# Value products of an attention quad in two parts instead of three (attention and FFN block, 8 cores)

**Profiler page.** One profiled execution on the slowest core, in us unless ns is written; L12 is line 12 of the kernel. 1 busy time (PEld: TensorE's weight loads), 2 busy tenths in 40 slices (PEclk: granted clock), 3 DMA queues, 4 the chain that ended last, 5 costly groups with the idle time before them and its releaser, 6 DMA issues.

```text
span 92.1 us, 2423 instructions; the slowest of 8 cores (91.2 to 92.1 us)
## 1 busy us (share of the span) xinstructions
PE 85.2 (93%) x973; PEld 50.2 (55%) x973; DVE 64.0 (70%) x105; ACT 58.2 (63%) x83; POOL 35.7 (39%) x40
## 2 busy tenths in 40 slices
PE   5998999899999999999999999999999999999900
PEld 3785654584424544443445474573579646589900
DVE  2869889919999999998899856598577004471330
ACT  5011999990789999789669977993596265700000
POOL 5894000075897105999491796630000000000000
PEclk9999999999999999999999999999999999999996
DMA  1689999665005100337310056160000000000050
GB/s 49 203 214 311 224 200 147 139 237 170 4 0 190 37 7 2 114 117 280 128 52 7 0 172 229 63 231 0 7 0 2 7 0 0 0 7 0 26 188 28
DMA packets 5509, 8.73 MB, mean 95 GB/s; under 512 B 744, under 2 KB 2296, under 8 KB 5496
## 3 DMA queue, kind: packets, MB, share of 16 engines
q1 hardware_dynamic: 5064, 7.36, 23.9%
q0 software_dynamic: 432, 1.18, 8.1%
HBM read 4.46 MB, written 0.52 MB: 54 GB/s over the span
## 4 chain that ended last, share of the span: by engine, by line
PE 54%; ACT 20%; POOL 6%; issue 6%; DVE 5%; DMA 3%; ACTq 0%; POOLq 0%; DVEq 0%
PE ps_m L966 14%; PE ps_ot L984 10%; PE ps_w L804 6%; PE ps_w L812 6%; PE ps_w L860 5%; PE ps_w L906 4%; DMA x_in<-in_x 3%; PE ps_m L826 2%; PE ps_w L923 2%; ACT feat_c L524 2%; POOL amp_work L295 2%; ACT feat_t L514 2%; ACT amp_work L463 2%; PE ps_m L923 2%; DVE stats L604 2%
## 5 line engine op out<-in xcount | busy, mean ns | idle before, releaser
L555 ACT ACTIVATE probs<-ps_m 128x1024 f32<-128x1024 f32 x20 | 19.6, 1020 | 8.3 <-PE ps_m L826 8.1
L679 DVE TENSOR_REDUCE row_max<-ps_m 128x2 f32<-128x1024 f32 (+2 forms) x14 | 12.3, 908 | 0.2 <-PE ps_m L826 0.2
L966 PE MATMUL ps_m<-stacks 64*128 64x512 f16 (+3 forms) x128 | 12.1, 298 | 0.1
L837 PE MATMUL ps_ot<-still 128*128 128x256 bf16 x68 | 10.6, 315 | 1.1 <-POOL still L381 1.1
L679 DVE TENSOR_REDUCE row_max<-ps_w 128x2 f32<-128x768 f32 (+2 forms) x10 | 7.6, 794 | 4.3 <-PE ps_w L826 4.3
L984 PE MATMUL ps_ot<-probs,v_all 128*32 128x512 f32 (+3 forms) x128 | 10.1, 438 | 0.0
L837 PEld LDWEIGHTS ps_ot<-still 128*128 128x128 bf16 x68 | 7.3, 113 | 3.3 <-POOL still L381 1.1
L804 PE MATMUL ps_w<-x_hi,w_f 128*128 128x512 f16 x32 | 8.9, 380 | 0.1
L698 DVE STREAM_TRANSPOSE w_f<-ps_ot 128x512 f32<-128x512 f32 x4 | 2.8, 708 | 8.3 <-PE ps_ot L984 8.3
L966 PE MATMUL ps_m<-strips 64*128 64x512 f16 (+3 forms) x64 | 7.6, 296 | 0.0
L966 PEld LDWEIGHTS ps_m<-stacks 64*128 64x128 f16 x128 | 4.6, 94 | 3.1 <-issue 1.4
(11 more groups left out here) (130 smaller groups left out, 188.1 us busy)
## 6 DMA issues: line engine op xcount, KB each, us to landing
stacks<-cs_part SPq DMA_DIRECT2D x8, 256.0 KB, 2.5
stacks<-dot_part SPq DMA_DIRECT2D x4, 256.0 KB, 2.4
stacks<-cs_part SPq DMA_DIRECT2D x8, 128.0 KB, 2.1
x_in<-in_x SPq DMA_DIRECT2D x2, 256.0 KB, 3.2
strips<-dot_part SPq DMA_DIRECT2D x4, 128.0 KB, 2.6
out<-x_in SPq DMA_DIRECT2D x2, 256.0 KB, 2.8
w_gu<-in_w_gate POOLq DMA_DIRECT2D x1, 384.0 KB, 9.2
w_d<-in_w_down POOLq DMA_DIRECT2D x1, 384.0 KB, 11.1
```

The source lines that it names most:

```text
L555: act.activation(probs[:, q, f], m_banks(s), ACT.Exp, scale=SCORE).then_inc(exp_done, 1)
L679: ins = dve.tensor_reduce(row_max[:, j, q, qt, f % 2::2], m_banks(s)[:, :, c0:c1], AX_X, ALU.max)
L837: pe.matmul(ps_o[:, half * S // 2:(half + 1) * S // 2], still[:, 0:P], still[:], start=True, stop=True)
L966: pe.matmul(banks[:, bank, col:col + width], v[:, KEY, kt * P:(kt + 1) * P], v[:, QRY, kt * P:S], start=(half == 0 and n < 2), stop=False)
```

**Starting point.**

| what | value |
|---|---|
| time, median of 3 runs | 94.1 us (94.02 to 94.18) |
| the profiled execution's own time | 93.97 us |
| its span, slowest core (all cores) | 92.1 us (91.2 to 92.1) |
| TensorE matmul busy | 85.2 us, 93% of the span |
| VectorE busy | 64.0 us, 70% |
| ScalarE busy | 58.2 us, 63% |
| GpSimd busy | 35.7 us, 39% |
| value products (L984), matmul instructions | 10.1 us busy, 128 instructions, 438 ns mean |
| exponentials (L555), 20 instructions | 19.6 us busy, 1020 ns mean |
| score products (L966, stacks) | 12.1 us busy, 128 instructions, 298 ns mean |

**Computes.**

```python
def reference(x, Wq, Wk, Wv, Wo, Wqp, Wkp, lambda_raw, w_gate, w_up, w_down):   # x: 8 x 512 x 256, 16 heads of 16
    xn = layernorm(x)
    return x + attn(xn, ...) + ffn(xn, ...)

def attn(x):
    q, k, v = split(x @ Wq), split(x @ Wk), split(x @ Wv)
    scores_dot = einsum('bihd,bjhd->bhij', q, k) * scale
    q_phi, k_phi = pi * tanh(split(x @ Wqp)), pi * tanh(split(x @ Wkp))
    q_cos, q_sin = amp_norm(q) * cos(q_phi), amp_norm(q) * sin(q_phi)
    k_cos, k_sin = amp_norm(k) * cos(k_phi), amp_norm(k) * sin(k_phi)
    scores_phase = (q_cos . k_cos + q_sin . k_sin) * scale
    scores = scores_dot + 0.5 * tanh(lambda_raw) * scores_phase
    attn = softmax(where(causal, scores, -inf), axis=-1)
    return einsum('bhij,bjhd->bihd', attn, v).reshape(b, s, d) @ Wo

def ffn(x):
    return (silu(x @ wg.T) * (x @ wu.T)) @ wd.T      # weights are int / 127
```

**Change tried.** The parts of a quad's value products were: key tile 0 once two exponentials of the quad are done, key tiles 1 and 3 once four are done, key tile 2 once all five are done. Now key tiles 1, 3 and 2 make one part behind the fifth exponential. In `ORDER`, that one part stands where the last of the three parts stood in each quad; the middle part's step is gone. In quad 0 the fills `S:0.1.0`, `M:1.0.1` and `S:0.1.1` thus stand ahead of the products of key tiles 1 and 3; in quad 2 the fill `S:1.1.2` does; in quads 1 and 3 the order of the instructions is the same, and only the wait ahead of key tiles 1 and 3 is for another exponential. The number and shapes of matmuls are unchanged.

```diff
-    M:1.0.2 S:0.0.3 HI:1.2.1 S:0.0.4 LO:1.2.2 M:1.0.3 HI:1.1.1 PV:0.1 S:0.1.0 M:1.0.1 S:0.1.1 NS:1.0 CS:1.1.1 HH:5 PV:0.2
-    S:0.1.2 LO:1.1.2 M:1.1.2 ST:1.0 S:0.1.3 S:0.1.4 OX:0 M:1.1.4 PV:1.0 PV:1.1 PV:1.2 HL:4 M:1.1.1 S:1.0.0 S:1.0.1 M:1.1.3
-    NS:1.1 S:1.0.2 S:1.0.3 ST:1.1 HL:5 S:1.0.4 DN:0 DN:1 S:1.1.0 S:1.1.1 OX:1 PV:2.0 PV:2.1 S:1.1.2 PV:2.2 OX:2 S:1.1.3
-    S:1.1.4 PV:3.0 PV:3.1 OT:0 PV:3.2 DN:2 DN:3 OP:0.0 OX:3 OT:1 OP:1.0 Y:0 OP:0.1 OP:1.1 Y:1"""
+    M:1.0.2 S:0.0.3 HI:1.2.1 S:0.0.4 LO:1.2.2 M:1.0.3 HI:1.1.1 S:0.1.0 M:1.0.1 S:0.1.1 NS:1.0 CS:1.1.1 HH:5 PV:0.1
+    S:0.1.2 LO:1.1.2 M:1.1.2 ST:1.0 S:0.1.3 S:0.1.4 OX:0 M:1.1.4 PV:1.0 PV:1.1 HL:4 M:1.1.1 S:1.0.0 S:1.0.1 M:1.1.3
+    NS:1.1 S:1.0.2 S:1.0.3 ST:1.1 HL:5 S:1.0.4 DN:0 DN:1 S:1.1.0 S:1.1.1 OX:1 PV:2.0 S:1.1.2 PV:2.1 OX:2 S:1.1.3
+    S:1.1.4 PV:3.0 OT:0 PV:3.1 DN:2 DN:3 OP:0.0 OX:3 OT:1 OP:1.0 Y:0 OP:0.1 OP:1.1 Y:1"""
...
-PV_PARTS = [((0,), 2), ((1, 3), 4), ((2,), 5)]
+PV_PARTS = [((0,), 2), ((1, 3, 2), 5)]
...
-                                                probs[:, qd % 2, f, bank, col:col + S - kt * P], start=(kt == 0), stop=(p == 2))
-                        if p == 2:
+                                                probs[:, qd % 2, f, bank, col:col + S - kt * P], start=(kt == 0), stop=(p == len(PV_PARTS) - 1 and kt == tiles[-1]))
+                        if p == len(PV_PARTS) - 1:
                             ins.then_inc(pv_done, 1)
```

**Outcome.** Run time went up by 1.5%.

| | before | after |
|---|---|---|
| time, median of 4 runs | 94.14 us (94.02 to 94.34) | 95.53 us (95.34 to 95.66) |
| ratio after / before | | 1.015, 95% interval 1.0122 to 1.0177 |
| profiled execution, span of the slowest core | 92.1 us | 93.8 us |
| spans of all cores | 91.2 to 92.1 us | 92.9 to 93.8 us |

What follows compares the result with a forecast made beforehand. TensorE was taken to bound the kernel from about 50 us to the output projection, so idle time goes straight to the end: 0.55 - 0.2 + 0.4 = 0.75 us on 94.1; predicted 94.8 us, range 94.4 to 95.2.

Steps and rivals of the forecast that it cites:

- That TensorE bounds this stretch and every idle moment reaches the end: From about 50 us to the output projection the waits chain on TensorE almost gapless; no other engine pays idle moments.
- That quad 0 loses the wait for the reduction: Quad 0: with the 16 products moved back, the maxima fill waits for VectorE's reduction ending at 56.45, leaving TensorE idle.
- The price of that wait: Quad 0: TensorE idles about 0.55 us, from the score fill's end at about 55.9 to the reduction's end at 56.45.
- The saving: Quad 0: one seam fewer gives back 0.16 us, plus some hundredths in a fill; 0.2 us in all.
- Quad 3: Last quad: the middle part waits for the fifth exponential, ending at 79.94 instead of weights loading from 79.54; 0.4 us idle.
- Quad 1: Value products of quad 1: counted as nothing, or a tenth of a us at most.
- Quad 2: Quad 2: only two steps swap, whose inputs are long there; costs nothing.
- The way to a faster kernel: Fill's wait made up later, fewer seams give 0.2 to 0.3 us in each of two quads; about 93.9 us, faster 0.07.

**Why the prediction had the direction right and the size wrong.**

The kernel before took 94.14 us and the kernel with the value products in two parts 95.53 us, 1.4 us more. The cause is idle TensorE on a chain that runs on TensorE without slack: the middle part of the products had filled the wait for a VectorE reduction in quad 0, and in quads 1 and 3 it now waits itself for the fifth exponential. With quad 0 put back to three parts the kernel took 94.81 us, with quads 1 and 3 put back 94.80 us, each against 94.06 us for the kernel before on the same chip. In the traces the two add up: 0.78 + 0.15 + 0.48 = 1.41 us.

**That TensorE bounds this stretch and every idle moment reaches the end: right.** The stretches without a new wait took the same time in both traces (3.49 us between quads 0 and 1, 3.30 us in quad 2), and nothing was given back.

**That quad 0 loses the wait for the reduction: right in mechanism.** With only the maxima fill moved one step back, so that a score fill runs during the reduction, the kernel took 94.69 us against 94.06 us, and quad 0 fell from 7.74 to 7.08 us, with the 24 products still in one piece.

**The price of that wait: wrong, and this is the step that failed.** The prediction put 0.55 us of idle time and 0.2 us of saving, net 0.35 us; the traces show 0.97 us of idle time and 0.19 us of saving, net 0.78 us. Two rows of the timeline before show how long the score fill holds TensorE, 56.78 - 56.06 = 0.72 us from its first matmul to the next fill's:

```profile
56.06 0.61 PE L966 MATMUL ps_m<-stacks 64*128 64x512 f16 x4
...
56.78 0.38 PE L923 MATMUL ps_w<-strips 64*128 64x512 f16 x2
```

After the change the same distance is 56.84 - 55.15 = 1.69 us, 0.97 us more. Two things make up the 0.42 us between this and the 0.55 of the forecast:

- 0.25 us from the reduction's end (56.59) to the fill's first matmul (56.84). The prediction let TensorE start at once. With the repeated waits taken out the distance was 0.06 us, so about 0.2 us of it come with the five separate waits ahead of the fill. The trace of before had this hand-over in sight, one maxima fill earlier: the reduction ended at 53.92 + 0.41 = 54.33, and the next fill's first matmul stood at 54.62, 0.29 us later:

```profile
53.92 0.41 DVE L679 TENSOR_REDUCE row_max<-ps_w 128x2 f32<-128x256 f32 x1
...
54.62 0.40 PE L923 MATMUL ps_w<-strips 64*128 64x384 f16 x4
```

- 0.17 us from the score fill ahead of the wait. The prediction took its start and its length from the chain of waits: 0.51 us behind the first matmul of the maxima fill before it (55.13 - 54.62), and 0.77 us long, its masks left out. In the timeline after, it starts 0.40 us behind that matmul (55.15 - 54.75) and holds TensorE for 0.72 us with its masks, so that it is over at 55.87. From there to the reduction's end are 56.59 - 55.87 = 0.72 us, not 0.55. The chain counts a group from the end of the one before, while matmuls overlap, so its starts are later than those of the timeline (the same score fill stands at 56.13 in the chain of before and at 56.06 in its timeline).

The saving was sized rightly: 0.14 us in the products (1.43 us in one piece against 1.00 + 0.57) and 0.05 us around them, against a forecast of 0.2.

The Trainium skill, Perfetto Trace Analysis, section Identifying Dependency Chains, says that an instruction that waits on several engines may have wait instructions inserted ahead of it. This fits the row "issue 0.25" between the reduction and the fill, which shrinks once four of the five waits are gone. The same page, in its section on the Tensor Engine Instruction, has a matmul's reported start lie behind the satisfied semaphores; the traces agree in that the wait shows only as distance ahead of 56.84, and not as busy time.

**Quad 3: right in mechanism, somewhat small.** The prediction put 0.4 us of waiting for the last exponential; the second part stood 1.34 us instead of 0.88 us behind the first, 0.46 us more, and the stretch grew by 0.48 us. Of the 0.46, 0.41 us are the wait up to the exponential's end and 0.05 us the hand-over, which the prediction again left out. It took 79.54 us for the loading of the middle part's weights; that is where the part's first matmuls start, and its first weights were loaded at 79.11:

```profile
79.11 0.13 PEld L984 LDWEIGHTS ps_ot<-probs,v_all 128*32 128x32 f32 x4 [0.30 <-ACT probs L555]
```

The sum needed the time of the matmuls, so this misreading cost nothing. An attempt to fill this wait with a step of the output projection brought back only 0.04 us inside the tail, since the step cost 1.24 us alone and had cost 0.94 us among its like. That kernel took 96.25 us, 0.7 us more than without the step; its median core needed 0.65 us more behind the last sum, and why is open.

**Quad 1: put at nothing, a tenth at most; it was 0.15 us.** On core 0 of the changed kernel the quad's last two exponentials end at 61.89 + 1.94 = 63.83, 0.96 us after its products begin at 62.87, where the second part was due 0.88 us after; its weights are loaded 0.05 us behind that end:

```profile
61.89 1.94 ACT L555 ACTIVATE probs<-ps_m 128x1024 f32<-128x1024 f32 x2
...
63.88 0.16 PEld L984 LDWEIGHTS ps_ot<-probs,v_all 128*32 128x32 f32 x8 [0.85 <-ACT probs L555]
```

A wait of 0.13 us, left out of the sum, is on the same chain as the others. That this quad and quad 3 cost time without any change of order is shown by the run with both put back to three parts, where each takes 2.29 us again.

**Quad 2: nothing, right.** With only this quad in two parts the trace has the same 4.94 us from its first value products to those of quad 3 as the kernel before.

**The way to a faster kernel** that the prediction allowed for was that fewer seams would give 0.2 to 0.3 us in two quads. Fewer seams gave 0.14 us in quad 0 and nothing elsewhere, and no later wait took up the idle time.

In sum 0.75 us were forecast (0.35 + 0.4) and 1.41 us came (0.78 + 0.15 + 0.48). Of the 0.66 us that were missing, 0.43 lie in quad 0, 0.15 in quad 1 and 0.08 in quad 3.

**What to carry to other kernels.**

Where one engine is the whole chain, a piece of work that is ready early is worth what it hides: before moving it, look up which wait stands behind the pieces that would step into its place. Price such a wait from the end of the work waited for to the first matmul behind a comparable wait in the same trace, hand-over included, and measure from first matmul to first matmul in the timeline, since the pieces of a chain start where the piece before ends. A swap that brings a ready piece into the gap can repair most of what was lost there (0.66 of 0.78 us in quad 0); a step set down alone may cost what it hides.

**What was not expected of the hardware.**

- A wait of TensorE that is one of five in a row took 0.25 to 0.29 us from the end of VectorE's reduction to the first matmul; the one wait for the exponential took 0.05 us from ScalarE's end, and with four of the five taken out the hand-over from VectorE took 0.06 us, too.
- Four matmuls of the output projection held TensorE for 1.24 us standing alone between value products, and 0.94 us within their own block.
- The 32 value products of a quad took 2.29 us in one piece, 1.00 + 1.43 = 2.43 us in two and 1.04 + 1.00 + 0.57 = 2.61 us in three pieces with fills between them.
- A kernel whose last sum starts at the same time as another's ended 0.65 us later in the median of its cores; its stores took 2.9 us from issue to landing instead of 2.6, and the cause is not known.
